# Pairwise interactions of 40 embeddings on one core: sums two groups behind, look-ups spread, one-hot matrices in halves, other first loads

## The diff under test

In PLAN the sums of a group (z) stand behind the left products (t) of the second group after it, where they stood behind those of the next one. The look-ups of tiles 1 to 3, the turns and the hot groups of tile 1 take other places in the first tile. ScalarE makes 22 of the one-hot matrices, where it made 12, and each in two halves of two fields, at two steps of the list. The second half of the first table is loaded from the queue of SyncE, behind the first ids of the hot fields, and the first block of the gathers' indices is loaded behind ScalarE's first conversion.

```diff
--- before.py
+++ after.py
@@ -83,6 +83,8 @@
 
 SCRATCH = 4096
 PROD_SLOTS = 4
+
+SUMS_BEHIND = 2
 T_SLOTS = 3
 ONEHOT_SLOTS = 6
 IDS_SLOTS = 4
@@ -101,8 +103,8 @@
     def group(n, of):
         groups.append((n, of))
         plan.append(("t", len(groups) - 1, 0, 0))
-        if len(groups) > 1:
-            plan.append(("z", len(groups) - 2, 0, 0))
+        if len(groups) > SUMS_BEHIND:
+            plan.append(("z", len(groups) - 1 - SUMS_BEHIND, 0, 0))
 
     plan.extend(("hot", 0, c, k) for c in range(HOT) for k in range(ROW_BLOCKS[c]))
     steps = beside_first_tile()
@@ -114,7 +116,7 @@
         for k, of in enumerate(COLD_GROUPS):
             group(n, of)
             plan.extend(steps[k])
-    plan.append(("z", len(groups) - 1, 0, 0))
+    plan.extend(("z", g, 0, 0) for g in range(len(groups) - SUMS_BEHIND, len(groups)))
     return plan, groups
 
 
@@ -123,15 +125,15 @@
 
     hot = [[(n, of) for of in HOT_GROUPS] for n in range(TILES)]
     blocks = [[(0, of) for of in COLD_GROUPS if of[2][0] == b] for b in range(1, Z_BLOCKS)]
-    return hot[0] + hot[1] + blocks[0] + blocks[1] + blocks[2] + blocks[3] + hot[2] + blocks[4] + blocks[5] + hot[3]
-
-
-
-LOOK_UPS = {(1, 0): (0, (7, 1)), (1, 1): (1, (6, 2)), (1, 2): (2, (4, 6)),
-            (2, 0): (4, (2, 2, 2, 1, 1)), (2, 1): (10, (2, 2, 2, 2)), (2, 2): (15, (2, 2, 2, 2, 2)),
-            (3, 0): (21, (2, 2, 2, 1, 1)), (3, 1): (27, (2, 1, 1, 1, 1, 1, 1)),
-            (3, 2): (35, (1, 1, 1, 1, 1, 1, 1, 1, 1, 1))}
-FIRST_TURN_AT = {3: (0, 3), 9: (0, 4), 14: (0, 5), 20: (0, 6), 26: (0, 7), 34: (0, 8), 45: (0, 9), 58: (1, 3)}
+    return hot[0] + blocks[0] + hot[1] + blocks[1] + blocks[2] + blocks[3] + hot[2] + blocks[4] + blocks[5] + hot[3]
+
+
+
+LOOK_UPS = {(1, 0): (1, (3, 3, 2)), (1, 1): (4, (3, 3, 2)), (1, 2): (8, (3, 3, 2, 2)),
+            (2, 0): (13, (2, 2, 1, 1, 1, 1)), (2, 1): (20, (2, 2, 1, 1, 1, 1)), (2, 2): (27, (2, 2, 2, 2, 1, 1)),
+            (3, 0): (34, (2, 2, 1, 1, 1, 1)), (3, 1): (41, (2, 2, 1, 1, 1, 1)),
+            (3, 2): (47, (2, 2, 2, 2, 1, 1))}
+FIRST_TURN_AT = {0: (0, 3), 7: (0, 4), 12: (0, 5), 19: (0, 6), 26: (0, 7), 33: (0, 8), 40: (0, 9), 58: (1, 3)}
 
 
 def beside_first_tile():
@@ -148,7 +150,7 @@
 
 def on_act(n, c, k):
 
-    return n >= 2 and k in (2, 5)
+    return (n == 1 and c > 0 and k in (2, 6)) or (n >= 2 and k in (1, 4, 7))
 
 
 TURN_AT = {0: 4, 1: 5, 9: 6, 17: 7, 25: 8, 33: 9}
@@ -197,7 +199,7 @@
 
 def made_to(j):
 
-    return (j + 1 - sum(ON_ACT[:j + 1]), sum(ON_ACT[:j + 1]))
+    return (j + 1 - sum(ON_ACT[:j + 1]), 2 * sum(ON_ACT[:j + 1]))
 
 
 Z_OF = [(n, of[2][0]) for n, of in GROUPS]
@@ -394,6 +396,8 @@
                 sp.dma_start(w[:, at, :], x["pairs"][:, at, :]).then_inc(w_loaded[last], 16)
 
             load_ids16(0, 0)
+            middle, last = (ROW_NUMBERS + half.stop * P for half in FIRST)
+            sp.dma_start(numbers_raw[:, middle:last], x["hot"][:, middle:last]).then_inc(first_loaded[1], 16)
             load_raw(1)
             load_ids16(0, 1)
             load_raw(2)
@@ -445,10 +449,8 @@
         @block.scalar
         def _(act):
 
-            middle, last = (ROW_NUMBERS + half.stop * P for half in FIRST)
+            middle = ROW_NUMBERS + FIRST[0].stop * P
             act.dma_start(numbers_raw[:, 0:middle], x["hot"][:, 0:middle]).then_inc(first_loaded[0], 16)
-            load_ids(act, 0)
-            act.dma_start(numbers_raw[:, middle:last], x["hot"][:, middle:last]).then_inc(first_loaded[1], 16)
 
             def split_hi(at, loaded):
                 act.wait_ge(loaded, 16)
@@ -459,21 +461,24 @@
                 nc.scalar.activation(piece[:, 1, at], raw[:, at], ACT.Copy).then_inc(mid_made, 1)
 
             split_hi(FIRST[0], first_loaded[0])
+            load_ids(act, 0)
             split_mid(FIRST[0], 0)
             split_hi(FIRST[1], first_loaded[1])
             split_mid(FIRST[1], 1)
             split_hi(blocks_of(1), raw_loaded[1])
             split_mid(blocks_of(1), 2)
 
-            def compare(j):
+            def compare(j, half):
                 n, c, k = HOT_STEPS[j]
                 u = n * HOT + c
-                act.wait_ge(ids16_loaded[u % IDS_SLOTS], 16 * (u // IDS_SLOTS + 1))
-                act.wait_ge(onehot_used, j - ONEHOT_SLOTS + 1)
-                to = onehot[:, j % ONEHOT_SLOTS, :, :]
-                nc.scalar.activation(to, ids16[:, u % IDS_SLOTS, :, :], ACT.Abs,
+                fields = slice(2 * half, 2 * half + 2)
+                if half == 0:
+                    act.wait_ge(ids16_loaded[u % IDS_SLOTS], 16 * (u // IDS_SLOTS + 1))
+                    act.wait_ge(onehot_used, j - ONEHOT_SLOTS + 1)
+                to = onehot[:, j % ONEHOT_SLOTS, fields, :]
+                nc.scalar.activation(to, ids16[:, u % IDS_SLOTS, fields, :], ACT.Abs,
                                      bias=minus_row_number[:, k:k + 1]).then_inc(distance_made, 1)
-                act.wait_ge(distance_made, made_to(j)[1])
+                act.wait_ge(distance_made, made_to(j)[1] - 1 + half)
                 nc.scalar.activation(to, to, ACT.Relu, bias=1.0, scale=-1.0).then_inc(onehot_made_act, 1)
 
             def take_z(n, b, g):
@@ -489,8 +494,9 @@
             for kind, n, c, k in PLAN:
                 if kind == "hot":
                     j = HOT_STEP[n, c, k] + ahead
-                    if j < len(HOT_STEPS) and ON_ACT[j]:
-                        compare(j)
+                    for half in range(2):
+                        if j - half < len(HOT_STEPS) and ON_ACT[j - half]:
+                            compare(j - half, half)
                 if kind == "z":
                     if n in Z_LAST:
                         take_z(*Z_LAST[n], n)
```

## The computation

```python
e = jnp.stack([tbl_0[ids[:, 0]], ..., tbl_39[ids[:, 39]]], axis=1)   # 2048 x 40 x 32
z = jnp.einsum('bke,kef,bkf->bk', e[:, I, :], W, e[:, J, :])         # 780 pairs (I < J)
h = jnp.concatenate([z, dense_ctx], axis=1)                          # 796
h = jnp.maximum(h @ W_top1 + b_top1, 0.0)                            # 512
h = jnp.maximum(h @ W_top2 + b_top2, 0.0)                            # 256
y = h @ W_top3                                                       # 1
```

## Where the time went without the edit

| | |
|---|---|
| time, median of 3 runs | 667.55 us (664.1 to 669.04) |
| time of the profiled execution | 663.46 us |
| its span | 661.7 us |
| PE busy | 638.8 us (97%), 6248 matmuls |
| DVE busy | 525.7 us (79%) |
| POOL busy | 433.2 us (65%) |
| ACT busy | 112.3 us (17%) |
| granted clock, mean | 0.995 |

### Its profile

How to read it: one execution, slowest core, us unless ns; L and a number is a source line. 1 busy time by engine, 2 the same in 40 slices (tenths; PEclk the granted TensorE clock), 3 DMA queues, 4 the chain that set the end, 5 groups by cost and what they waited for, 6 DMA issues and landing times.

```text
span 661.7 us, 14004 instructions
## 1 busy us (share of the span) xinstructions
PE 638.8 (97%) x6248; PEld 186.2 (28%) x6248; DVE 525.7 (79%) x500; ACT 112.3 (17%) x129; POOL 433.2 (65%) x452
## 2 busy tenths in 40 slices
PE   4697999999999999999999999999999999999998
PEld 1233333333322222222222222222222222222243
DVE  5997899999989988787888787888787878787700
ACT  2203553544110011001101110011010100110101
POOL 4777777777777777777777777777777777600000
PEclk9899999999999999999999999999999999999999
DMA  8933220100041001000100010000100100000000
GB/s 231 312 79 77 49 48 13 14 14 14 14 157 17 15 16 15 14 14 15 15 14 14 15 15 14 14 14 15 15 15 14 15 16 14 14 1 1 2 1 0
DMA packets 24348, 22.58 MB, mean 34 GB/s; under 512 B 8208, under 2 KB 22688, under 8 KB 24160
## 3 DMA queue, kind: packets, MB, share of 16 engines
q0 software_dynamic: 14336, 7.37, 7.7%
q1 hardware_dynamic: 9392, 13.56, 6.8%
q10 hardware_dynamic: 560, 0.75, 0.4%
HBM read 21.65 MB, written 0.01 MB: 33 GB/s over the span
## 4 chain that ended last, share of the span: by engine, by line
POOL 56%; PE 23%; issue 18%; DMA 1%; DVE 1%; ACT 0%; DVEq 0%; ACTq 0%; POOLq 0%
POOL rows L440 56%; PE z_ps L659 6%; PE t_ps L638 6%; PE t_ps L692 4%; PE aux_ps L680 4%; PE t_ps L643 1%; PE t_ps L696 1%; PE aux_ps L687 1%; DMA ids_all<-in_ids 1%; DVE prod L573 1%; PE aux_ps L672 0%; DMA rows<-in_tbl,ids_all 0%; ACT h L534 0%; PE aux_ps L702 0%; DVEq L271 0%
## 5 line engine op out<-in xcount | busy, mean ns | idle before, releaser
L440 POOL DMA_INDIRECT rows<-in_tbl,ids_all x448 | 433.0, 966 | 143.8 <-issue 136.2
L573 DVE TENSOR_TENSOR prod<-t_ps,et_odd 128x1024 f32<-128x1024 f32 x180 | 208.6, 1202 | 49.1 <-PE t_ps L638 43.3
L573 DVE TENSOR_TENSOR prod<-t_ps,et_even 128x1024 f32<-128x1024 f32 x180 | 208.0, 1200 | 30.1 <-PE t_ps L638 26.3
L659 PE MATMUL z_ps<-prod,pick_sb 128*32 128x512 f32 x1560 | 213.8, 606 | 1.5 <-DVE prod L573 0.7
L638 PE MATMUL t_ps<-et_hot,w 32*128 32x512 f32 x704 | 102.9, 640 | 0.0
L615 PE MATMUL aux_ps<-onehot,piece 128*32 128x512 bf16 x1176 | 84.7, 396 | 15.7 <-DVE piece L548 14.2
L659 PEld LDWEIGHTS z_ps<-prod,pick_sb 128*32 128x32 f32 x1560 | 31.6, 108 | 159.3 <-DVE prod L573 144.5
L559 DVE TENSOR_SCALAR onehot<-ids,numbers_raw 128x2048 bf16<-128x2048 int16 (+1 forms) x92 | 63.4, 731 | 2.3 <-DMA ids<-in_hot_ids 1.6
L615 PEld LDWEIGHTS aux_ps<-onehot,piece 128*32 128x32 bf16 x1176 | 36.1, 100 | 69.6 <-issue 28.9
L680 PE MATMUL aux_ps<-z_even,w 128*32 128x512 f32 x384 | 55.0, 592 | 0.0
L573 DVE TENSOR_TENSOR prod<-t_ps,et_hot 128x1024 f32<-128x1024 f32 (+1 forms) x40 | 42.8, 1112 | 13.2 <-PE t_ps L643 10.6
(11 more groups left out here) (40 smaller groups left out, 241.5 us busy)
## 6 DMA issues: line engine op xcount, KB each, us to landing
rows<-in_tbl,ids_all POOLq DMA_INDIRECT x448
ids<-in_hot_ids SPq DMA_DIRECT2D x12, 512.0 KB
w<-in_w SPq DMA_DIRECT2D x1, 1792.0 KB
w<-in_pairs SPq DMA_DIRECT2D x2, 576.0 KB, 11.4
w<-in_pairs SPq DMA_DIRECT2D x2, 448.0 KB
numbers_raw<-in_hot SPq DMA_DIRECT2D x1, 640.0 KB, 11.2
w<-in_pairs SPq DMA_DIRECT2D x2, 320.0 KB, 7.8
numbers_raw<-in_hot SPq DMA_DIRECT2D x1, 512.0 KB, 7.8
```

Source lines behind the costliest of these rows:

```text
L440: nc.gpsimd.indirect_dma_start(rows[:, q % ROW_SLOTS, b, s * DIM:(s + 1) * DIM], None, x[f"tbl_{field}"], bass.IndirectOffsetOnAxis(ap=ids ...
L573: nc.vector.tensor_tensor(prod[:, g % PROD_SLOTS, 2 * half:2 * half + size, :], ps[:, 0:size, :], et(n, right).unsqueeze(1).to_broadcast([ ...
L659: last = nc.tensor.matmul(z_ps[col * DIM:(col + 1) * DIM, :], pick[:, slot, :], prod[:, g % PROD_SLOTS, u, :], start=(g == column[0]), sto ...
```

## Measured

Run time stayed within half a per cent, up by 0.4%.

| | before | changed |
|---|---|---|
| median of 20 runs | 666.91 us | 669.34 us |
| range of the runs | 664.08 to 669.04 | 665.9 to 670.45 |
| time of the profiled execution | 663.46 us | 665.9 us |
| span of it | 661.7 us | 664.1 us |

The ratio is 1.004, with a 95% interval of 1.0029 to 1.0052: a loss of 0.4%. The profiled executions are the fastest seen of either kernel, so the rows tell where the time goes in a good execution.

The account below looks back on a forecast made before the run. The gather chain, then TensorE alone from the last tile's late transpose, was taken to bound the kernel. Terms +2.5 - 1 - 0.5, about +1 us on 667.55 us, gave 668.5 us, between 663.0 and 674.0 us.

Parts of the forecast that it names:

- the gathers bound the end: The unbroken gathers on GpSimd release the last tile's chunk 5 transpose at 498.72 us; delaying the first gather moves the end.
- The later start: Indices loaded behind ScalarE's first conversion land at 9.2 to 11.2 us, so gathers start 1.5 to 3.5 us later.
- the sum: The forecast's total over the whole kernel: +2.5 - 1 - 0.5, about +1 us, on 667.55 us.
- GpSimd was to get back about 1 us: In the gather chain, fewer comparisons on VectorE may give GpSimd back about 1 us.
- The late sums: Behind the last tile's rows, late sums can fill about 1 us of TensorE's last wait for products; counted as 0.5.
- The three terms: Later gather start +2.5 us, GpSimd's time back -1 us, late sums at the end -0.5 us.
- TensorE's gain ahead of the rows: Before 498 us TensorE waits less for table pieces and products: 3 to 6 us, not on the path that ends.
- The two sides arrive together: At chunk 5 of the last tile TensorE waited only 0.2 us for rows, so TensorE and gathers meet there together.

## Looking back

### Why the prediction was right, and where its terms were off

The main cause of the measured 0.4% loss is the later load of the first indices. It starts the chain of 448 gathers 2.7 us later, that chain releases the last tile on TensorE, and the rest of that tile follows behind it, 164 us. With the load put back alone the changed kernel took 664.84 us instead of 669.34 us; with the late load alone the kernel before took 670.86 us instead of 666.7 us. The fall of TensorE's clock behind its wait of 8.6 us costs 1.42 us more in the profiled execution, but that comes from the rest of the change: with the load put back TensorE still waits 8.4 us, and still loses 1.41 us.

- That the gathers bound the end was right. In the kernel before they run from 8.03 us, with 0.3 us from one to the next, to the rows that release chunk 5 of the last tile, 163 us ahead of the end. With the late load alone the indices landed 3.1 us later (10.89 us) and that release came 2.7 us later; with the whole change it was 2.7 and 1.4 us.
- The later start was sized at 1.5 to 3.5 us, 2.5 us in the sum: 2.71 us measured.
- GpSimd was to get back about 1 us from fewer comparisons on VectorE: the chain of gathers was 1.28 us shorter. That the comparisons are the reason wasn't tried by itself; up to 179.1 us, while look-ups run, a gather took 1010 ns after and 1022 ns before, and from there to 498 us it took 945 and 944 ns. With the late load alone, and no comparison moved, the chain was 0.45 us shorter (11.17 to 499.01 us); with the load put back and all the comparisons moved it was 0.73 us shorter (8.33 to 495.89 us). So it is likely that only a part of the 1.28 us is theirs.
- The late sums were to save about 1 us at the end, 0.5 us in the sum: 0.46 us measured from the first whole group behind the late rows to the end. The last wait for products, 0.7 us in the kernel before, is gone.
- What the sum lacked is the clock. The three terms that it had come to 2.71 - 1.28 - 0.46 = 0.97 us between the profiled executions, as forecast; the spans differ by 2.4 us, and the remaining 1.42 us is the stretch behind the wait, at 0.50 and 0.67 of the clock. The reasoning had TensorE wait for the rows, but let it go on at full speed. The Trainium skill's page "TensorE: Matmul & The Clock Gate" says, under "HAM oscillation", that a wait for a transfer can throttle the array again, so that the next work starts cold; the trace agrees, with 0.50 of the clock in the 2 us behind the wait.
- TensorE's gain ahead of the rows was put at 3 to 6 us and is larger. The transpose of chunk 5 was reached at 491.7 us instead of 498.6 us (500.29 less the wait of 8.64 us, against 498.85 less 0.24 us), 7 us earlier even with 3.6 us of new waits for rows before it. With a quarter of the gathers left out of both kernels the change makes 9.3 us. Little of it reaches the end, as was forecast: with the early load put back the rest of the change is worth 0.3% (ratio 0.9973) in the medians, and loses 0.5 us between the profiled executions, because TensorE comes early, waits and goes on at the lower clock.
- "The two sides arrive together" was read from one execution, the fastest of the kernel before. Without a quarter of its gathers that kernel took 661.61 us in the median instead of 666.7 us, so that in most executions the rows seem to hold it back, by up to 5 us. In the profiled execution with fewer gathers TensorE was also 1.6 us earlier ahead of that point, so the share of the rows isn't isolated. If it is most of the 5 us, TensorE had slack already, and a faster one could show even less.
- Luck had a part in how close the time came. The sum set out from 667.55 us, the median of 3 runs, where 20 runs give 666.91 us; that 0.64 us covers part of the 1.4 us by which the forecast change (+1 us) fell short of the measured one (+2.4 us). And that the medians differ by 2.4 us, as the spans do, is a coincidence: in the medians the late load costs 4.5 us and the rest of the change gives back 1.9 us, between the profiled executions they cost 1.9 and 0.5 us.

What stays open: putting the early load back moved the median by 4.5 us, the profiled execution only by 1.9 us. Most executions that weren't profiled are longer, and whether their indices land later or their gathers run slower can't be read from the traces. Two things point to the wait for rows and the clock behind it, without showing them. Of 17 executions of the kernel before, the seven with a mean granted clock of 0.994 or 0.995 took 663.56 to 666.29 us, the seven with 0.992 took 666.63 to 667.76 us, and the three with 0.990 took 668.57 to 669.16 us. And the changed kernel with a quarter of the gathers left out took 652.17 to 652.45 us in four executions, where with all of them its 20 executions lie within 4.55 us.

### What to carry to other kernels

Where two chains meet, look for where they meet last: here TensorE reached a late transpose 7 us earlier and none of it was seen, since an unbroken chain of gathers set the time of that transpose. The engine that comes early can even lose by it: behind the longer wait it went on at half its clock, for 1.4 us. A small load that starts such a chain belongs ahead of all that can wait, and issuing it 3.5 us later cost more than all the rest of the change brought to the end. A wait in a single profile, 0.2 us here, is no measure of the slack of the kernel: taking part of the suspected chain away shortened the median by 5 us in the kernel before and by 17 us in the changed one.

### What the runs showed of the hardware that was not expected

A wait of 5.2 us in the middle of dense work was followed by half of TensorE's granted clock: 0.50 for some 4 us behind it in the kernel with the late load alone, which lost 1.8 us from the transpose to the end. Behind the longer waits, 8.6 us in the changed kernel and 8.4 us with the load put back, the clock came back sooner, at 0.50 and then about 0.7 in the next two stretches of 2 us, and 1.4 us were lost; so the loss doesn't grow with the wait in these cases. The rows show why: the clock fell while TensorE still stood waiting, so that a part of the low stretch cost nothing. In the changed kernel, where the transpose starts at 500.29 us (us, PE busy, PE clock, DMA share, GB/s):

```profile
496.00:497.00 1.00, 0.00 (x0) 0.85 0.08 9
497.00:498.00 1.00, 0.00 (x0) 0.50 0.07 7
```

And with the late load alone, where it starts at 501.54 us:

```profile
498.30:499.30 1.00, 0.00 (x0) 0.78 0.01 3
499.30:501.50 2.20, 0.00 (x0) 0.50 0.09 15
```

The clock was low some 3.6 us ahead of the transpose in the first and some 2.7 us ahead of it in the second (estimates from the shares 0.85 and 0.78).

A wait of one length went either way. TensorE stands 2.7 us ahead of its first transpose both in the kernel before and in the one with the late load alone; from 64 to 70 us the first was then granted 0.72 of the clock and the second all of it:

```profile
64.00:70.00 6.00, 5.42 (x68) 0.72 0.12 22
...
64.00:70.00 6.00, 6.00 (x111) 1.00 0.10 21
```

The flight of the small load of indices was 5.8 to 6.9 us whenever it was issued: 6.56 and 6.86 us from 1.20 us on, 6.53 us from 4.36 us on, 5.79 us from 4.68 us on. An issue 3.2 to 3.5 us later was a landing 2.7 to 3.1 us later.
